# Attention's product with V turned round, in four column tiles of 32

## Chip, cores and metric

The kernel runs on the 8 cores of one Trainium2 chip, with no exchange between them. Each core takes 2048 of the 16384 tokens as its queries and the 8192 tokens of its batch as keys. The metric is the time on the device, in microseconds, of the slowest core.

## The reference

```python
xn = layernorm(x)                                   # x: 2 x 8192 x 1024, float32
q, k, v = xn @ Wq + bq, xn @ Wk + bk, xn @ Wv + bv  # 16 heads of 64
attn = softmax(q @ k.T / 8)                         # over all 8192 keys
y = xn + (attn @ v) @ Wo + bo
a = (y - mean(y)) * rsqrt(var(y) + 1e-3) * gamma + beta
p, e = top2(softmax(xn @ gate_w))                   # 8 experts, p renormalised
f = sum_e p_e * ((silu(xn @ Wg[e]) * (xn @ Wu[e])) @ Wd[e])
out = x + a + f
```

## The kernel before

The 16 heads are worked in 8 pairs (`NP`). A pair has 4 blocks of 512 queries (`NQB`) and 64 chunks of 128 keys (`KC`), one *step* for each, so 256 steps a pair (`STEPS`) and 2048 in all (`NSTEP`). A step g of TensorE's program is:

- `scores(g)`, L902: two matmuls, one per head, 64 rows of K^T stationary (row tiles at 0 and 64), 512 queries moving, into one half of psA. Two halves alternate, so step g waits for the exponential of g-2.
- `times_v(g-2)`, L920: for each head four matmuls with 128x128 exponentials as the stationary operand and 65 moving columns, 64 of V and one of ones, into psB. So the context comes out with queries on the partitions and its denominator is the 65th column.
- `prepare(g)`, L839, L843 and L848: K, Q and V projections of the *next* pair, spread by `side_work` as units of one 512-column matmul (K, Q) or four 128-column ones in two halves (V). A pair has 16 x (8 + 8) + 4 x 8 = 288 units over 256 steps. The second pair's are fitted into the last 144 steps of the first.

ScalarE runs one exponential a step, 128x1024 from psA to `pt` (L1106, four slots). VectorE moves projections out of psK (L1187, L1193) and psV (L1231), and at the end of each block of 64 steps `finish_block` copies psB to `cx` (L1486, L1487), takes the reciprocals of the denominators (L1492) and writes the normalised context to `ctxb` (L1499), queries on the partitions. TensorE leaves out the product in the step behind a block's end and does two in the next (`products`, `turns`), waiting for `v_cx`.

The first 128 steps (`A_STEPS`) are different: they run while x is still loaded, normalised and turned, 512 keys at a time, in groups of eight steps that alternate between two query blocks, and `sum_group` (L1473 to L1477) adds each group to `cx`. From step 112 (`PREP_AT`) on, the normalisation is over.

In the last pair no projections are left. From its second block on `early_tile` puts the output projection of the 16 query tiles beside the steps, one tile in 15 steps: TensorE turns the tile's context with the identity (L979, "tr", 8 matmuls), VectorE (L1532) or, for the last four tiles, ScalarE (L1133) copies it to `ctxt` ("ev"), and TensorE multiplies with Wo (L992 and L995, "wo", 18 matmuls in 11 steps). The last four tiles come behind the last step, between prepared units of the first expert block (`FIRST_FILL`, `fill_units`, L1045). Then 39 blocks of 128 tokens go through the experts (L1045 and L1078); weights arrive by DMA in rings. SyncE's and GpSimd's queues load x, weights and blocks on semaphores counted by step (`t_s`, `t_pv`) or tile (`t_ca`).

All of it is one hand-written order per engine.

## Time and profile before

| | |
|---|---|
| median of 3 runs | 3000.16 us (2991.97 to 3005.22) |
| profiled execution | 3019.15 us, span of its slowest core 3017.6 us |
| spans of the eight cores | 2965.6 to 3017.6 us |
| granted TensorE clock, mean | 0.990 to 0.995 of full |
| TensorE matmuls | 2868.7 us busy (95%), 38146 instructions |
| TensorE weight loads | 1792.2 us (59%) |
| ScalarE | 2116.5 us (70%), exponentials 1924.8 of it |
| VectorE | 662.5 us (22%) |
| product with V (L920) | 855.0 us busy in 16384 matmuls |
| scores (L902) | 803.4 us busy in 4096 matmuls |

All rows are of the slowest core, core 3. Busy times of matmuls overlap and include modelled ends, so a group's busy time is not what it costs. What one kind of work costs is the distance from its start to the next kind's start. The step counts in the program (one exponential each) give the length of a stage: a stretch that holds n exponentials is n steps.

### The profile page before, as it was taken

What the parts mean: (1) busy time and instruction counts of PE and PEld (TensorE: products, weight loads), DVE (VectorE), ACT (ScalarE), POOL (GpSimd) and SP (SyncE); (2) the same over time, 40 slices, a digit from 0 to 9 for tenths busy, and PEclk for the clock granted to TensorE, in tenths of its full rate; (3) what the DMA queues carried; (4) which work ended last, traced back from release to release, by engine and by line L of the source; (5) the groups of instructions that cost most, each with busy time, mean ns of one, the idle gap of its engine ahead of it and who ended that gap; (6) DMA issues with size and microseconds to landing.
All of it is one profiled execution on the core that took longest, in us unless ns stands there. A gap on an engine that the chain in (4) does not pass through costs nothing.

```text
span 3017.6 us, 91213 instructions; the slowest of 8 cores (2965.6 to 3017.6 us)
## 1 busy us (share of the span) xinstructions
PE 2868.7 (95%) x38146; PEld 1792.2 (59%) x38146; DVE 662.5 (22%) x1137; ACT 2116.5 (70%) x2318; POOL 628.3 (21%) x651
## 2 busy tenths in 40 slices
PE   5899999999999999999999998999999999999998
PEld 3555555555555555555555554444677777877876
DVE  6773111111111111111111111255411111111111
ACT  5889999999999999999999999999111111111111
POOL 3771000010011000100000001023433333333332
PEclk9999999999999999999999999999999999999999
DMA  8875556675666656666675564022377367367361
GB/s 237 248 230 187 197 104 138 160 149 140 153 140 156 153 127 163 150 143 134 135 158 122 129 139 155 34 72 83 106 201 203 65 167 201 68 165 200 71 166 14
DMA packets 136393, 434.85 MB, mean 144 GB/s; under 512 B 77056, under 2 KB 77264, under 8 KB 103744
## 3 DMA queue, kind: packets, MB, share of 16 engines
q0 software_dynamic: 67888, 264.64, 37.7%
q1 hardware_dynamic: 68112, 164.38, 18.7%
q8 instruction: 319, 5.23, 0.7%
q14 instruction: 74, 0.61, 0.1%
HBM read 852.55 MB, written 169.66 MB: 339 GB/s over the span
## 4 chain that ended last, share of the span: by engine, by line
PE 81%; ACT 9%; DMA 5%; issue 3%; DVE 1%; POOL 0%; another core or an unknown queue 0%; SPq 0%; POOLq 0%; ACTq 0%; DVEq 0%
PE psB L920 20%; PE psA L902 19%; PE psA L1045 16%; ACT pt L1106 9%; PE psK L839 7%; PE psV L848 6%; PE psB L1078 4%; DMA ringd<-wsc,widx 3%; PE psK L1078 2%; PE psV L1078 2%; PE psK L843 2%; PE psK L848 1%; PE psK L992 1%; DMA ringu<-wsc,widx 1%; DMA xst<-x 1%
## 5 line engine op out<-in xcount | busy, mean ns | idle before, releaser
L1106 ACT ACTIVATE pt<-psA 128x1024 bf16<-128x1024 f32 x2048 | 1924.8, 1047 | 86.5 <-PE psA L902 61.9
L920 PEld LDWEIGHTS psB<-vx,pt 128*128 128x128 bf16 x16384 | 612.2, 98 | 466.2 <-issue 466.0
L920 PE MATMUL psB<-vx,pt 128*128 128x65 bf16 x16384 | 855.0, 195 | 9.0 <-issue 7.3
L902 PE MATMUL psA<-qt,kt 64*128 64x512 bf16 x4096 | 803.4, 387 | 39.3 <-ACT pt L1106 37.3
L1045 PE MATMUL psA<-xtb,ringu 128*128 128x128 bf16 x9984 | 581.5, 220 | 24.0 <-issue 14.5
L1045 PEld LDWEIGHTS psA<-xtb,ringu 128*128 128x128 bf16 x9984 | 568.3, 98 | 47.7 <-issue 31.8
L902 PEld LDWEIGHTS psA<-qt,kt 64*128 64x128 bf16 x4096 | 203.7, 92 | 466.6 <-issue 381.6
L1146 ACT ACTIVATE silb<-psA 128x512 f32<-128x512 f32 x156 | 93.2, 597 | 486.4 <-PE psA L1045 481.0
L839 PE MATMUL psK<-xnTs,wqkv 128*128 128x512 bf16 x1024 | 359.1, 384 | 1.6 <-DVE vx L1231 1.0
L848 PE MATMUL psV<-wqkv,xnTs 128*128 128x128 bf16 x3584 | 326.8, 219 | 3.5 <-issue 3.5
L738 POOL DMA_INDIRECT ringu<-wsc,widx x156 | 158.3, 1015 | 343.3 <-PE psA L1045 319.9
L848 PEld LDWEIGHTS psV<-wqkv,xnTs 128*128 128x128 bf16 x3584 | 215.3, 98 | 6.1 <-issue 5.4
L1625 DVE TENSOR_TENSOR hidb<-silb,psA 128x512 bf16<-128x512 f32 x156 | 107.3, 688 | 491.0 <-ACT silb L1146 491.0
L1187 DVE TENSOR_SCALAR kt<-psK,bkr 128x512 bf16<-128x512 f32 x112 | 84.1, 751 | 571.1 <-PE psK L839 571.1
L1231 DVE TENSOR_TENSOR vx<-psV,bvr 128x512 bf16<-128x512 f32 x112 | 77.7, 694 | 537.6 <-PE psV L848 537.6
L722 POOL DMA_DIRECT2D wsc<-gate_up x64 | 34.3, 536 | 751.3 <-PE psA L902 750.9
L1078 PE MATMUL psB<-ringd,hidb 128*128 128x512 bf16 x640 | 143.6, 382 | 7.9 <-DMA ringd<-wsc,widx 5.9
L1078 PE MATMUL psK<-ringd,hidb 128*128 128x512 bf16 x304 | 116.2, 382 | 5.3 <-DMA ringd<-wsc,widx 5.3
L738 POOL DMA_INDIRECT ringd<-wsc,widx x78 | 77.2, 989 | 207.6 <-PE psV L1078 87.4
L1078 PE MATMUL psV<-ringd,hidb 128*128 128x512 bf16 x304 | 116.2, 382 | 0.0
L1169 ACT ACTIVATE yst<-psB,slots 128x512 f32<-128x512 f32 x20 | 13.8, 688 | 137.6 <-PE psB L1078 137.6
L1078 PEld LDWEIGHTS psB<-ringd,hidb 128*128 128x128 bf16 x640 | 62.0, 99 | 80.8 <-issue 11.7
(187 smaller groups left out, 1427.1 us busy)
## 6 DMA issues: line engine op xcount, KB each, us to landing
xnTs<-xnT SPq DMA_DIRECT2D x91, 1024.0 KB
wsc<-gate_up POOLq DMA_DIRECT2D x64, 1024.0 KB, 9.1
xst<-x SPq DMA_DIRECT2D x64, 512.0 KB, 7.9
wsc<-down POOLq DMA_DIRECT2D x32, 1024.0 KB, 8.8
xnT<-xnTs SPq DMA_DIRECT2D x16, 1024.0 KB, 7.9
xs<-zero POOLq DMA_DIRECT2D x13, 792.0 KB, 4.4
xre<-x SPq DMA_DIRECT2D x16, 512.0 KB
out<-outst POOLq DMA_DIRECT2D x16, 512.0 KB, 3.0
```

What stands on the lines that cost most here:

```text
L738: E.indirect_dma_start(out=piece(pc), out_offset=None, in_=d_wsc, in_offset=bass.IndirectOffsetOnAxis(ap=widx[:, b * NPIECE + pc:b * NPIEC ...
L839: return E.matmul(psK[:], weights(p, 1)[:, c * 128:(c + 1) * 128], chunk3(m)[:, c, :], start=(c == 0), stop=(c == DC - 1))
L848: return E.matmul(ps[:, j * 128:(j + 1) * 128], chunk3(m)[:, c, j * 128:(j + 1) * 128], weights(p, 2)[:, c * 128:(c + 1) * 128], start=(j ...
L902: mm = E.matmul(psA[:, o:o + 512], kt[p % 2][hh * 64:hh * 64 + 64, kc * 128:(kc + 1) * 128], qt_[p % 2][hh * 64:hh * 64 + 64, qb * 512:(qb ...
L920: mm = E.matmul(psB[:, hh * 512 + j * 65:hh * 512 + j * 65 + 65], pt[:, po:po + 128], vx[p % 2][:, vo:vo + 65], start=(group_start(g) and ...
L1045: mm = E.matmul(psA[:, o:o + BT], ringu[:, wo:wo + 128], xtb[:, xo:xo + BT], start=(s == 0 and q % 2 == 0 and c == 0), stop=(s == 1 and q ...
L1078: mm = E.matmul(acc[(b % 2) * 2 + dh], hidb[:, ho:ho + BT], ringd[:, wo:wo + 512], start=(fc == 0), stop=(fc == FC - 1))
L1106: E.activation(pt[:, (g % 4) * 1024:(g % 4 + 1) * 1024], psA[:, (g % 2) * 1024:(g % 2 + 1) * 1024], AF.Exp, bias=EXP_BIAS, scale=0.125).th ...
L1146: E.activation(silb[:, (n % 2) * 512:(n % 2 + 1) * 512], psA[:, (n % 2) * 1024:(n % 2) * 1024 + 512], AF.Silu).then_inc(a_sil, 1)
L1187: E.tensor_scalar(out=kt[p % 2][:, c * 512:(c + 1) * 512], in0=psK[:], scalar1=bkr[:, p:p + 1], scalar2=None, op0=ALU.add).then_inc(v_k, 1)
L1231: E.tensor_tensor(out=v_chunk(p, c), in0=ps[:].rearrange("p (j h o) -> p j h o", j=4, h=2), in1=bvr[:, (p % 2) * 128:(p % 2 + 1) * 128].re ...
L1625: E.tensor_mul(hidb[:, ho:ho + 512], silb[:, (n % 2) * 512:(n % 2 + 1) * 512], psA[:, (n % 2) * 1024 + 512:(n % 2) * 1024 + 1024]).then_in ...
```

## The change

The product with V is turned round. V is now the stationary operand, 128 keys by 32 columns, and the exponentials stream, 512 queries: four matmuls a step, each in its own column tile (two for each head), each writing 32 partitions of psB's first bank. The context thus comes out turned, features on the partitions and queries along the row, as the output projection wants it, and "tr", "ev", `ctxt` and their semaphores go. The denominators come from 32 columns of ones (`ones32`) against the same exponentials: in every odd step four more matmuls of 512 columns, in which column tiles 0 and 2 take the even step's keys and 1 and 3 the odd step's, into psB's second bank. V's tiles lose their 65th column. VectorE copies both banks (`take_block`), and spread over the steps behind a block (`FINISH`) it swaps the halves of the sums between partitions, adds them, and per query tile takes a full 128x128 reciprocal and multiplies. `v_ct` counts tiles, not blocks. The wait for the sums' bank is a second semaphore, `v_dn`. Waits on `t_ca` become waits on `t_wa`, the end of a half of the output projection. `FIRST_FILL` goes from 12 to 20. The core of the diff:

```diff
--- before.py
+++ after.py
-PE_TAIL = tail_events([(("tr", 0), 0), (("tr", 1), 2)] + [(("wo", i), 4 + i * 11 // 18) for i in range(18)])
-DVE_TAIL = tail_events([(("ev", 0), 1), (("ev", 1), 3), (("xn", 0), 5), (("y", 0), 9), (("y", 1), 15),
+PE_TAIL = tail_events([(("wo", i), 4 + i * 11 // 18) for i in range(18)])
+DVE_TAIL = tail_events([(("xn", 0), 5), (("y", 0), 9), (("y", 1), 15),
                         (("norm", 0), 19), (("out", 0), 25)])
-ACT_TAIL = tail_events([(("ev", 0), 1), (("ev", 1), 3), (("xn", 0), 5)])
-
-
-FIRST_FILL, FILL_STEPS = 12, 64
+ACT_TAIL = tail_events([(("xn", 0), 5)])
+
+
+def finish_events():
+
+    parts = [("swap", 0, 1), ("swap", 1, 2), ("add", 0, 3)] + [("tile", i, 5 + 2 * i) for i in range(4)]
+    at = {}
+    for n in range(NP * NQB - 1):
+        start = A_STEPS + 32 + 16 * n if n < 2 else A_STEPS + KC * (n - 1) + 1
+        for what, i, off in parts:
+            at.setdefault(start + off, []).append((what, n, i))
+    return at
+
+
+FINISH = finish_events()
+
+
+FIRST_FILL, FILL_STEPS = 20, 64
...
+            def key_sums(g):
+
+                if g == 1:
+                    E.wait_ge(v_one, 1)
+                if group_start(g - 1) and g > 1:
+                    E.wait_ge(v_dn, group_of(g))
+                for gg in (g - 1, g):
+                    for hh in range(2):
+                        j = 2 * hh + gg % 2
+                        po = (gg % 4) * 1024 + hh * 512
+                        mm = E.matmul(psB[32 * j:32 * j + 32, 512:1024], ones32[:], pt[:, po:po + 512],
+                                      start=group_start(g - 1), stop=group_end(g), tile_position=(0, 32 * j))
+                return mm
+
             def times_v(g):
                 p, _, kc = where(g)
                 E.wait_ge(a_exp, g + 1)
...
                 elif g % STEPS == 0:
                     E.wait_ge(v_v, NCH * (p + 1))
                 for hh in range(2):
-                    for j in range(4):
-                        po = (g % 4) * 1024 + hh * 512 + j * 128
-                        vo = (kc * 2 + hh) * 65
-                        mm = E.matmul(psB[:, hh * 512 + j * 65:hh * 512 + j * 65 + 65], pt[:, po:po + 128],
-                                      vx[p % 2][:, vo:vo + 65], start=(group_start(g) and j == 0),
-                                      stop=(group_end(g) and j == 3))
+                    po = (g % 4) * 1024 + hh * 512
+                    for j in (2 * hh, 2 * hh + 1):
+                        vo = kc * 128 + j * 32
+                        mm = E.matmul(psB[32 * j:32 * j + 32, 0:512], vx[p % 2][:, vo:vo + 32], pt[:, po:po + 512],
+                                      start=group_start(g), stop=group_end(g), tile_position=(0, 32 * j))
+                if g % 2:
+                    mm = key_sums(g)
                 mm.then_inc(t_pv, 1)
...
             def early_tile(t, what, i):
 
-                half = i if what == "tr" else i // 9
+                half = i // 9
                 ps = psK if half == 0 else psV
-                if what == "tr":
-                    if t == 0 and half == 0:
-                        E.wait_ge(v_k, gen_a(NP * NCH - 1, 0) + 1)
-                        E.wait_ge(v_v, NP * NCH)
-                    if half == 0:
-                        E.wait_ge(v_ct, (NP - 1) * NQB + t // 4 + 1)
+                if i == 0:
+                    E.wait_ge(d_wo_, 48)
+                    E.wait_ge(v_ct, (NP - 1) * TQ + t + 1)
+                if i % 9 == 0:
                     if t:
                         E.wait_ge(v_ya, 2 * t - 1 + half)
-                    for c in range(4):
-                        cc = half * 4 + c
-                        mm = E.matmul(ps[:, c * 128:(c + 1) * 128],
-                                      ctxb[:, t * D + cc * 128:t * D + (cc + 1) * 128], idn[:],
-                                      start=(c == 0), stop=(c == 3))
-                    mm.then_inc(t_ca, 1)
-                    return
-                if i == 0:
-                    E.wait_ge(d_wo_, 48)
-                    if t < NE:
-                        E.wait_ge(v_ca, 2 * t + 2)
+                    elif half == 0:
+                        E.wait_ge(v_k, gen_a(NP * NCH - 1, 0) + 1)
                     else:
-                        E.wait_ge(a_ca, 2 * (t - NE) + 2)
+                        E.wait_ge(v_v, NP * NCH)
                 if i % 9 < 8:
                     c = i % 9
-                    E.matmul(ps[:], ctxt[:, (t % 2) * D + c * 128:(t % 2) * D + (c + 1) * 128],
+                    E.matmul(ps[:], ctxb[:, t * D + c * 128:t * D + (c + 1) * 128],
                              wob[:, c * D + half * 512:c * D + half * 512 + 512], start=(c == 0), stop=False)
                 else:
                     E.matmul(ps[:], onesb[:], bob[:, half * 512:half * 512 + 512],
...
 
                 E.wait_ge(t_pv, SLOTS * (n + 1))
-                co = (n % 2) * 520
-                if n >= 2:
+                co = (n % 2) * 512
+                if n < 2:
+                    E.tensor_copy(cx[:, co:co + 512], psB[:, 0:512]).then_inc(v_cx, 1)
+                    E.tensor_copy(dn[:, co:co + 512], psB[:, 512:1024]).then_inc(v_dn, 1)
+                else:
                     E.wait_ge(v_cx, n - 1)
-                if n < 2:
-                    E.tensor_copy(cx[:, co:co + 260], psB[:, 0:260])
-                    E.tensor_copy(cx[:, co + 260:co + 520], psB[:, 512:772]).then_inc(v_cx, 1)
+                    E.wait_ge(v_dn, n - 1)
+                    E.tensor_tensor(out=cx[:, co:co + 512], in0=cx[:, co:co + 512], in1=psB[:, 0:512],
+                                    op=ALU.add).then_inc(v_cx, 1)
+                    E.tensor_tensor(out=dn[:, co:co + 512], in0=dn[:, co:co + 512], in1=psB[:, 512:1024],
+                                    op=ALU.add).then_inc(v_dn, 1)
+
+            def take_block(n):
+
+                co = (n % 2) * 512
+                E.wait_ge(v_ct, 4 * (n - 1))
+                E.wait_ge(t_pv, KC * (n + 1))
+                E.tensor_copy(cx[:, co:co + 512], psB[:, 0:512]).then_inc(v_cx, 1)
+                E.tensor_copy(dn[:, co:co + 512], psB[:, 512:1024]).then_inc(v_dn, 1)
+
+            def finish_block(what, n, i):
+
+                p, qb = n // NQB, n % NQB
+                co = (n % 2) * 512
+                if what == "swap":
+                    if i == 0:
+                        E.wait_ge(v_cx, max(n + A_GROUPS - 1, A_GROUPS))
+                        E.wait_ge(v_dn, max(n + A_GROUPS - 1, A_GROUPS))
+                        E.wait_ge(v_ct, 4 * n)
+                    lo, hi = 64 * i, 64 * i + 32
+                    E.tensor_copy(rden[lo:lo + 32, :], dn[hi:hi + 32, co:co + 512])
+                    E.tensor_copy(rden[hi:hi + 32, :], dn[lo:lo + 32, co:co + 512]).then_inc(v_sw, 1)
+                elif what == "add":
+                    E.wait_ge(v_sw, 2 * n + 2)
+                    E.tensor_tensor(out=rden[:], in0=rden[:], in1=dn[:, co:co + 512], op=ALU.add).then_inc(v_su, 1)
                 else:
-                    E.tensor_tensor(out=cx[:, co:co + 260], in0=cx[:, co:co + 260], in1=psB[:, 0:260], op=ALU.add)
-                    E.tensor_tensor(out=cx[:, co + 260:co + 520], in0=cx[:, co + 260:co + 520],
-                                    in1=psB[:, 512:772], op=ALU.add).then_inc(v_cx, 1)
-
-            def finish_block(n):
-
-                p, qb = n // NQB, n % NQB
-                co = (n % 2) * 520
-                if n >= 2:
-                    E.wait_ge(t_pv, KC * (n + 1))
-                    E.tensor_copy(cx[:, co:co + 260], psB[:, 0:260])
-                    E.tensor_copy(cx[:, co + 260:co + 520], psB[:, 512:772]).then_inc(v_cx, 1)
-                E.wait_ge(v_cx, max(n + A_GROUPS - 1, A_GROUPS))
-                if n == 1:
-                    E.wait_ge(v_ct, 1)
-                cx3 = cx[:, co:co + 520].rearrange("p (i o) -> p i o", o=65)
-                E.reciprocal(rden[:], cx3[:, :, 64]).then_inc(v_rd, 1)
-                E.wait_ge(v_rd, n + 1)
-                if n == 0:
-                    E.wait_ge(d_xn, 16)
-                for hh in range(2):
-                    dst = ctxb[:].rearrange("p (t n) -> p t n", t=TQ)[:, 4 * qb:4 * qb + 4,
-                                                                      p * 128 + hh * 64:p * 128 + hh * 64 + 64]
-                    op = E.tensor_tensor(out=dst, in0=cx3[:, 4 * hh:4 * hh + 4, 0:64],
-                                         in1=rden[:, 4 * hh:4 * hh + 4].unsqueeze(2).to_broadcast([128, 4, 64]),
-                                         op=ALU.mult)
-                op.then_inc(v_ct, 1)
+                    q = slice(i * 128, i * 128 + 128)
+                    t = 4 * qb + i
+                    E.wait_ge(v_su, n + 1)
+                    E.reciprocal(rden[:, q], rden[:, q]).then_inc(v_rd, 1)
+                    E.wait_ge(v_rd, 4 * n + i + 1)
+                    if n == 0:
+                        E.wait_ge(d_xn, 16)
+                    E.tensor_tensor(out=ctxb[:, t * D + p * 128:t * D + (p + 1) * 128],
+                                    in0=cx[:, co + i * 128:co + (i + 1) * 128], in1=rden[:, q],
+                                    op=ALU.mult).then_inc(v_ct, 1)
...
-            finish_block(NP * NQB - 1)
+            last = NP * NQB - 1
+            take_block(last)
+            finish_block("swap", last, 0)
+            finish_block("swap", last, 1)
+            finish_block("add", last, 0)
+            for i in range(4):
+                finish_block("tile", last, i)
```

## Rows read from the trace of the kernel before

**Rows 1.** The page, busy tenths in 40 slices, and the granted clock of TensorE

```profile
PE   5899999999999999999999998999999999999998
...
ACT  5889999999999999999999999999111111111111
...
PEclk9999999999999999999999999999999999999999
```

**Rows 2.** Windows: PE, PEld, DVE, ACT, POOL busy (count); PEclk, DMA share, GB/s

```profile
core 3: us, PE busy (x) PEld busy (x) DVE busy (x) ACT busy (x) POOL busy (x), PEclk, DMA share, GB/s
56.00:104.00 48.00, 41.42 (x554) 25.69 (x550) 31.47 (x63) 32.73 (x33) 24.68 (x18) 0.96 0.70 211
104.00:235.00 131.00, 120.09 (x1630) 74.15 (x1629) 96.49 (x195) 115.20 (x119) 91.51 (x65) 0.99 0.81 251
235.00:395.00 160.00, 159.84 (x2109) 86.81 (x2105) 39.11 (x96) 146.60 (x144) 13.17 (x21) 1.00 0.47 162
395.00:1850.00 1455.00, 1428.26 (x19383) 779.59 (x19383) 199.54 (x344) 1420.87 (x1536) 108.44 (x180) 0.99 0.63 140
1850.00:1915.00 65.00, 50.48 (x662) 28.57 (x662) 2.43 (x6) 60.52 (x67) 9.82 (x8) 0.95 0.45 163
1915.00:2104.00 189.00, 183.55 (x2232) 87.58 (x2230) 91.43 (x129) 183.95 (x193) 48.91 (x43) 1.00 0.21 70
2104.00:2170.00 66.00, 58.52 (x658) 43.54 (x659) 36.78 (x47) 15.42 (x22) 34.91 (x31) 0.95 0.35 125
2170.00:3017.60 847.60, 803.39 (x10686) 650.25 (x10685) 130.99 (x187) 115.14 (x187) 279.55 (x257) 0.99 0.54 136
```

**Rows 3.** Timeline of ScalarE: start, length (us), instructions merged, their count

```profile
1719.56 6.55 ACT L1106 ACTIVATE pt<-psA 128x1024 bf16<-128x1024 f32 x7
```

**Rows 4.** Timeline, all engines, from 1700.52: start, length, engine, line, idle before

```profile
1700.52 0.10 PEld L902 LDWEIGHTS psA<-qt,kt 64*128 64x128 bf16 x2 [0.24 <-issue]
1700.52 0.39 PE L902 MATMUL psA<-qt,kt 64*128 64x512 bf16 x2
1700.84 0.30 PEld L920 LDWEIGHTS psB<-vx,pt 128*128 128x128 bf16 x8 [0.23 <-issue]
1700.84 0.42 PE L920 MATMUL psB<-vx,pt 128*128 128x65 bf16 x8
1701.07 0.10 PEld L843 LDWEIGHTS psK<-xnTs,wqkv 128*128 128x128 bf16 x1
1701.10 0.38 PE L843 MATMUL psK<-xnTs,wqkv 128*128 128x512 bf16 x1
1701.40 0.10 PEld L902 LDWEIGHTS psA<-qt,kt 64*128 64x128 bf16 x2 [0.24 <-issue]
1701.41 0.39 PE L902 MATMUL psA<-qt,kt 64*128 64x512 bf16 x2
1701.72 0.30 PEld L920 LDWEIGHTS psB<-vx,pt 128*128 128x128 bf16 x8 [0.23 <-issue]
1701.73 0.42 PE L920 MATMUL psB<-vx,pt 128*128 128x65 bf16 x8
1701.95 0.13 PEld L843 LDWEIGHTS psK<-xnTs,wqkv 128*128 128x128 bf16 x2
1701.99 0.59 PE L843 MATMUL psK<-xnTs,wqkv 128*128 128x512 bf16 x2
1702.51 0.10 PEld L902 LDWEIGHTS psA<-qt,kt 64*128 64x128 bf16 x2 [0.42 <-issue]
1702.52 0.39 PE L902 MATMUL psA<-qt,kt 64*128 64x512 bf16 x2
```

**Rows 5.** Timeline in the first stage of projections, V's beside the scores

```profile
250.28 0.39 PE L902 MATMUL psA<-qt,kt 64*128 64x512 bf16 x2
...
250.60 0.42 PE L920 MATMUL psB<-vx,pt 128*128 128x65 bf16 x8
...
250.86 0.61 PE L848 MATMUL psV<-wqkv,xnTs 128*128 128x128 bf16 x8
...
251.40 0.39 PE L902 MATMUL psA<-qt,kt 64*128 64x512 bf16 x2
```

**Rows 6.** Timeline in the last pair, output projection beside the scores

```profile
2008.93 0.39 PE L902 MATMUL psA<-qt,kt 64*128 64x512 bf16 x2
...
2009.25 0.42 PE L920 MATMUL psB<-vx,pt 128*128 128x65 bf16 x8
...
2009.51 0.59 PE L992 MATMUL psV<-wob,ctxt 128*128 128x512 bf16 x2
...
2010.04 0.39 PE L902 MATMUL psA<-qt,kt 64*128 64x512 bf16 x2
```

**Rows 7.** Groups of TensorE from 1915 to 2104: turning matmuls

```profile
L979 PE MATMUL psV<-idn,ctxb 128*128 128x128 bf16 x48 | 4.6, 219 | 0.0
L979 PE MATMUL psK<-idn,ctxb 128*128 128x128 bf16 x48 | 4.6, 219 | 0.0
```

**Rows 8.** Groups from 1000 to 1200: VectorE (busy, mean ns, idle before)

```profile
L1187 DVE TENSOR_SCALAR kt<-psK,bkr 128x512 bf16<-128x512 f32 x14 | 10.5, 751 | 75.0 <-PE psK L839 75.0
...
L1231 DVE TENSOR_TENSOR vx<-psV,bvr 128x512 bf16<-128x512 f32 x14 | 9.7, 694 | 76.2 <-PE psV L848 76.2
...
L1499 DVE TENSOR_TENSOR ctxb<-cx,rden 128x256 bf16<-128x256 f32 x8 | 3.1, 423 | 0.4
...
L1486 DVE COPY cx<-psB 128x260 f32<-128x260 f32 x4 | 1.7, 428 | 3.4 <-PE psB L920 3.4
```

**Rows 9.** Timeline behind the last exponential: the last block, then its first tile

```profile
2104.92 0.43 DVE L1486 COPY cx<-psB 128x260 f32<-128x260 f32 x1 [5.14 <-PE psB L920]
2105.27 0.42 DVE L1487 COPY cx<-psB 128x260 f32<-128x260 f32 x1
2105.79 0.20 DVE L1492 RECIPROCAL rden<-cx 128x8 f32<-128x8 f32 x1
...
2106.10 0.76 DVE L1499 TENSOR_TENSOR ctxb<-cx,rden 128x256 bf16<-128x256 f32 x2
...
2111.42 0.59 ACT L1133 ACTIVATE ctxt<-psK 128x512 bf16<-128x512 f32 x1
...
2112.65 0.59 PE L992 MATMUL psK<-wob,ctxt 128*128 128x512 bf16 x2 [2.25 <-ACT ctxt L1133]
```

More of the change, by code:

```diff
@@ L434, in build_program @@
         t_pv = sem("t_pv")
-        t_ca = sem("t_ca")
         t_wa = sem("t_wa")
@@ L1126, in prog_scalar, with late_tile @@
                 exponential(g)
-            def late_tile(t, what, half):
+            def late_tile(t):
                 i = t % 2
-                if what == "ev":
-                    E.wait_ge(t_ca, 2 * t + half + 1)
-                    E.wait_ge(t_wa, 2 * (t - 1))
-                    E.activation(ctxt[:, i * D + half * 512:i * D + half * 512 + 512],
-                                 (psK if half == 0 else psV)[:], AF.Copy).then_inc(a_ca, 1)
-                else:
-                    E.wait_ge(d_o[i], 16 * (t // 2 + 1))
-                    E.wait_ge(v_out, t - 1)
-                    E.activation(yf[:, i * D:(i + 1) * D], xre[:, i * D:(i + 1) * D], AF.Identity,
-                                 bias=nmr[:, t:t + 1], scale=rstd[:, t:t + 1]).then_inc(a_xf, 1)
+                E.wait_ge(d_o[i], 16 * (t // 2 + 1))
+                E.wait_ge(v_out, t - 1)
+                E.activation(yf[:, i * D:(i + 1) * D], xre[:, i * D:(i + 1) * D], AF.Identity,
+                             bias=nmr[:, t:t + 1], scale=rstd[:, t:t + 1]).then_inc(a_xf, 1)
             def silu(b, u):
@@ L1152, in prog_scalar @@
                     if t >= NE:
-                        late_tile(t, *what)
+                        late_tile(t)
                 for k in (fill_units(v) if v < FILL_STEPS else ()):
@@ L1529, in early_tile @@
                 y = yf[:, i * D:(i + 1) * D]
-                if what == "ev":
-                    E.wait_ge(t_ca, 2 * t + half + 1)
-                    E.tensor_copy(ctxt[:, i * D + half * 512:i * D + half * 512 + 512], ps[:]).then_inc(v_ca, 1)
-                elif what == "xn":
+                if what == "xn":
                     E.wait_ge(d_o[i], 16 * (t // 2 + 1))
@@ L1603, in prog_vector @@
                 elif group_end(g - 2):
-                    finish_block((g - 2) // KC)
-                if g == A_STEPS + 32:
-                    finish_block(0)
-                    finish_block(1)
+                    take_block((g - 2) // KC)
+                for what, n, i in FINISH.get(g, ()):
+                    finish_block(what, n, i)
                 if g < NSTEP - STEPS:
@@ L1629, in prog_vector @@
                 for what, t in DVE_TAIL.get(NSTEP + v, ()):
-                    if t < NE or what[0] not in ("ev", "xn"):
+                    if t < NE or what[0] != "xn":
                         early_tile(t, *what)
```

31 lines of the change are left out of this document (17 added, 14 removed).

## The prediction

> **What bounds the kernel now.** I read the slices first. From the fourth slice to the twenty-seventh both TensorE and ScalarE stand at 8 or 9 tenths and the granted clock is near full; behind that TensorE alone is full [rows 1]. A full TensorE row does not say that the engine is the bound, since the ends of matmuls are modelled, so I went on to stretches cut where the exponentials count out whole stages [rows 2]: 144 steps take 160 us (1.111 each), then 1536 steps take 1455 us (0.947), then the last pair's 67 and 193 steps take 65 and 189 us (0.97 and 0.98). In the 1536 steps ScalarE is busy 1420.9 of 1455 us, 0.925 per step, and seven exponentials in a row take 6.55 us with the last one's tail [rows 3]. So its floor is about 0.92 a step, and nothing of the change touches it.
>
> Next, what TensorE needs for a step, read from starts in the timeline, as the next start is real where an end is modelled [rows 4]. In an ordinary step scores start at 1700.52, the product with V at 1700.84 (0.32 later), the projection's matmul at 1701.10 (0.26 later), the next scores at 1701.41 (0.31 later): 0.89 us. The step from 1701.41 to 1702.52 has two projection matmuls and takes 1.11; the second unit costs 0.215 to 0.22. With V's projection instead the two units end with the scores at 251.40, 0.54 behind their start, and the step takes 1.12 [rows 5]. Two facts carry the whole forecast. A 512-column matmul that is followed by one of the same shape costs 0.215; where the shape of the tiling changes, another 0.10 is lost (0.31 behind the projection, 0.32 behind the scores). And the two scores matmuls, in different row tiles, take one 0.215 between them, not two: together they last 0.39, where a single projection matmul lasts 0.38.
>
> A pair has 288 projection units over 256 steps, 1.125 a step. So TensorE needs 0.89 + 0.125 x 0.215 = 0.917, ScalarE 0.92: the two are level, and the measured 0.947 is what they cost together. In the 144 steps ahead of them there are two units a step: 1.105 by this sum, 1.111 measured. The sum holds within 1 per cent, so anything added to TensorE's step adds to the time almost in full.
>
> **The product with V.** Removed: eight loads of 128 columns and eight 65-column matmuls, 0.26 a step [rows 4]. Added: four loads of 32 columns and four matmuls that each stream 512 columns; and in every second step four more for the sums of keys. No row shows a column tile. The nearest is the pair of row tiles in the scores: 0.32 from their start to that of another shape, loads and emptying included. I take this for the four column tiles, and 0.215 for the four sums, which have the same shape: 0.32 + 0.215/2 = 0.4275 a step on average. The change of shape now comes three times a step rather than twice: 0.10 of it is the difference between 0.215 and this 0.32. So a step costs 0.4275 - 0.26 = 0.167 us more. Bounds: below, if the engine did not empty at either end of the column tiles, their set is 0.215 + 0.107 = 0.32 and the scores fall to 0.215; above, if tiles do not overlap at all, 4 x 0.215 a set.
>
> The Trainium skill (TensorEngine Tiling, Key Properties) says that changing the tiling mode drains the engine while tiles of one mode work in parallel; the 0.10 us at each change in [rows 4] agrees, for row tiles. Its page TensorE: Matmul & The Clock Gate (Part 3, Measured speedup) has three column tiles of 512 columns at 2.38 times; by that, as an estimate, a set of four would cost some 4 x 0.215 / 3.2 = 0.27 rather than 0.215, +0.055 a set, and no row here shows a column tile.
>
> **Stage by stage.** (a) The 1536 steps: 0.917 + 0.167 = 1.084; with the 0.6 per cent by which measured steps exceed the sum (1.111 for 1.105), 1.0905. 1536 x 1.0905 = 1675, less 1455 = +220. ScalarE, at 0.92, falls behind TensorE and hides nothing any more. (b) The 144 steps: TensorE is already the bound, +0.167 x 144 = +24. (c) The first 112 steps with normalisation beside them: TensorE is busy 41.4 of 48 and 120.1 of 131 us, VectorE 31.5 and 96.5 [rows 2]. Between nothing and 0.167 each, 0 to +19; nearer the full amount, +12. (d) The last pair, first block of queries (64 steps, no projections): scores and product are 0.32 + 0.4275 = 0.75 against ScalarE's 0.92. ScalarE goes on hiding it: 0. (e) Its other 192 steps carry the output projection, 18 matmuls per 15 steps, in 11 of them; a step with two of them takes 1.11 now [rows 6]. New TensorE need for 15 steps: 15 x 0.7475 + 18 x 0.215 + 11 x 0.10 = 16.2, and four of the steps, without such work, are held at 0.92 by ScalarE, which adds up to 0.7: 16.8 or 1.12 a step, against 189/193 = 0.98: +0.14 x 192 = +26. Gone from there are the turning matmuls, 9.2 us busy in 96 instructions [rows 7], already left out of the 16.2.
>
> (f) VectorE. Per block of 64 steps it now copies 2 x 512 columns rather than 2 x 260, at 0.69 to 0.75 for a 512-wide pass over PSUM and 0.43 for one of 260 [rows 8]: +0.6. Added are four copies of 32 partitions (no such row; between the 0.20 of the narrow reciprocal [rows 9] and 0.75), one add (0.69), four reciprocals (between 0.20 and 0.75) and four products (up to 0.43). In all some 7 us against 1.9. Cover: VectorE is busy 199.5 of 1455 us [rows 2], and the pieces are spread over a dozen steps, so none delays an evacuation of psK or psV by more than one piece. PSUM's context half is released after one 0.7 copy, where two copies of 0.43 came before, and the sums' half after another 0.7, but it is wanted only in the second step of a group. 0. Without that cover it would be up to 5 us x 32 blocks. In the first 128 steps a group of eight takes 2 x 0.27 more, part of (c).
>
> (g) Behind the last exponential: VectorE's last block runs bare. Before, from 2104.92 to the end of the products at 2106.86, 1.9 us, and then turning, copying and the output projection at 2112.65 [rows 9]. After, some 5 to 6 us to the first tile, with 20 rather than 12 prepared units (8 x 0.22 more TensorE work ahead of it), but the turning, its ScalarE copies (0.59 each) and one hand-over per tile are gone. -6 to +5; I take -2. The expert stage of 850 us is not touched. Waits moved on SP and GpSimd (the block loads now behind the output projection of tiles 0 to 2) release long before their loads are used: 0.
>
> Sum: 220 + 24 + 12 + 0 + 26 + 0 - 2 = +280 on the profiled execution's 3019.15 (span 3017.6). That run lies 0.6 per cent above the median of 3000.16, so +280 makes 3299 of the profiled execution and 3280 of the median, which is the forecast.
>
> **Rivals.**
> 1. Loads in the way. The four loads of a set run one behind the other rather than side by side. In the product with V now, load and matmul come every 0.26/8 = 0.033 [rows 4]; three more such loads ahead of each set are 0.10 a step: 0.10 x 1900 steps = +190, 3470. The scores' two loads, 0.10 us together as a single one is [rows 4], speak against it. The Trainium skill (TensorEngine Tiling, Restrictions and Gotchas) says that column tiling excludes Fast Weight Load, which leans towards this rival; no row shows a column tile's load.
> 2. Cheap exit. Only row tiles need the engine emptied, so the projection follows the column tiles as it followed the product with V. 0.10 less a step: 0.32 + 0.3225 + 0.242 + 0.10 = 0.98, 1536 x (0.986 - 0.947) = +60, (b) +10, (c) +5, (e) +10: +85, 3085. In [rows 4] every loss touches the scores, so the rows cannot exclude it.
> 3. No overlap. If four column tiles run one after another, a set costs 0.86 + 0.10 and sums 0.43 a step: +1.13 a step over 1900 steps, some 5200. If two of four overlap, 0.32 a step over the forecast, some 3890. Against it: the row tiles overlap fully.
> 4. Faster. The emptying disappears on both sides of the column tiles, tiled shapes following each other freely: scores 0.215, set 0.3225, projections 0.242, way back 0.10, in all 0.88. TensorE would fall under ScalarE's 0.92, and the 1536 steps would come at 0.925, -34; (b) -7, (c) -5, (e) -10: -56, 2944. It decides as soon as the set with its changes costs under 0.29 a step, where the forecast has 0.43. Against it: 0.32 behind the scores in every step.
> 5. The change does not do what it says: fewer weight loads bring nothing if TensorE stays level with ScalarE, the time within 0.5 per cent. This needs a set of 0.29.
>
> **How the numbers follow.** Forecast 0.56, rival 1 0.14, rival 2 0.11, rival 3 0.12, rival 4 0.04, rival 5 0.03. The time is the forecast's, 3280. The range takes in forecast and rivals 1 and 2, 81 in 100: 3080 to 3480. Slower by over 0.5 per cent (about what a measurement of this kernel can tell from none): 0.56 + 0.14 + 0.11 + 0.12 = 0.93; within 0.03; faster 0.04.
>
> **What would show it.** In the timeline of the changed kernel: four 512-column matmuls into psB starting within some 10 ns, 0.32 to the projection in even steps, 0.53 in odd ones, and 1.0 to 1.2 us a step in the middle; ScalarE with idle time released by the scores in each step; the 1536 steps in about 1675 us. Starts 0.03 apart or more show rival 1, 0.215 apart rival 3; a projection 0.22 behind the last set rival 2. Wrong altogether if ScalarE still has no idle time.

## The result and the profile after

The changed kernel takes 3338 us (median of ten runs, lowest 3331) against 3004 before: ratio 1.110, 95% interval 1.106 to 1.113. Forecast were 3280 and a range of 3080 to 3480. Executions in which a whole die ran at a lower clock than the other are in these two medians, and in no other comparison here. The profiled execution's span is 3339.5 us, 321.9 more than before.

The page's slices of the changed kernel, as [rows 1] of before:

```profile
PE   5999999999999999999999999999989999999998
...
ACT  4887789988898988889999999898821111111111
```

ScalarE, at 9 tenths through the attention before, is at 7 to 9 now, and TensorE is full. The windows of the changed kernel, cut at the exponentials of steps 0, 112, 256, 1792, 1856 and behind the last, with the columns of [rows 2] (PE, PEld, DVE, ACT, POOL; clock; DMA share; GB/s):

```profile
56.35:240.87 184.52, 175.18 (x1946) 81.74 (x1944) 134.57 (x256) 147.82 (x150) 116.04 (x82) 1.00 0.76 233
240.87:428.50 187.63, 187.45 (x1828) 67.76 (x1824) 59.56 (x126) 147.05 (x144) 13.23 (x21) 1.00 0.40 138
428.50:2140.74 1712.24, 1706.69 (x16324) 575.75 (x16320) 358.38 (x585) 1541.66 (x1536) 108.47 (x180) 1.00 0.63 119
2140.74:2204.70 63.96, 54.55 (x516) 15.21 (x512) 8.82 (x16) 59.29 (x64) 9.82 (x8) 0.95 0.50 165
2204.70:2430.31 225.61, 212.64 (x1758) 55.70 (x1758) 96.32 (x135) 189.44 (x193) 48.93 (x43) 0.98 0.18 58
```

| stage | before | after | more | forecast |
|---|---|---|---|---|
| (c) first 112 steps | 178 | 184.5 | +6 | +12 |
| (b) 144 steps | 160 | 187.6 | +27 | +24 |
| (a) 1536 steps | 1455 | 1712.2 | +257 | +220 |
| (d) last pair, first block | 64 | 64.0 | 0 | 0 |
| (e) its other 192 steps | 189.5 | 225.6 | +36 | +26 |
| (g) behind the last exponential | 913 | 909 | -4 | -2 |

The cuts of [rows 2] go through exponentials, and each of these counts in both windows: its 113, 67 and 193 steps are 112, 64 and 192, as in the table. The prediction took the counts as steps, so the 0.97 and 0.98 a step that it has for the last pair were 1.00 and 0.99, which moves (e) by under 1 us. The 1536 steps now cost 1.115 each. ScalarE is busy for 1.004 a step in them, more than its 0.925 of before, because fewer of its exponentials overlap at their ends: two take 2.00 us in the timeline below, where seven took 6.55 [rows 3]. What it waits for stands in the waits of the changed kernel (engine, line, for whom: us in total, times, longest):

```profile
ACT pt L1127 <- PE psA L918: 281.0, 1183, 4.5
...
PE psK L1012 <- DVE ctxb L1527: 7.6, 2, 3.8
```

Before, the first of these waits came to 61.9 us. One step and the next in the timeline of the changed kernel, to be held against [rows 4]; L918 is the scores, L950 the product with V, L933 the sums of keys, L864 the projection of V:

```profile
1200.47 0.39 PE L918 MATMUL psA<-qt,kt 64*128 64x512 bf16 x2
1200.79 0.10 PEld L950 LDWEIGHTS psB<-pt,vx 128*32 128x32 bf16 x4 [0.23 <-issue]
1200.79 0.40 PE L950 MATMUL psB<-pt,vx 128*32 128x512 bf16 x4
1200.96 2.00 ACT L1127 ACTIVATE pt<-psA 128x1024 bf16<-128x1024 f32 x2 [0.17 <-PE psA L918]
...
1201.12 0.40 PE L864 MATMUL psV<-wqkv,xnTs 128*128 128x128 bf16 x4
...
1201.45 0.39 PE L918 MATMUL psA<-qt,kt 64*128 64x512 bf16 x2
...
1201.77 0.40 PE L950 MATMUL psB<-pt,vx 128*32 128x512 bf16 x4
...
1202.00 0.39 PE L933 MATMUL psB<-pt,ones 128*32 128x512 bf16 x4
...
1202.32 0.40 PE L864 MATMUL psV<-wqkv,xnTs 128*128 128x128 bf16 x4
...
1202.65 0.39 PE L918 MATMUL psA<-qt,kt 64*128 64x512 bf16 x2
```

The four matmuls into psB last 0.40 us together, with their four loads in 0.10; in the odd step the four against the ones start 0.23 behind them. The step from 1200.47 to 1201.45 takes 0.98, that from 1201.45 to 1202.65 1.20. Three times a step some 0.1 us goes by on top of the 0.215 of one pass of 512 columns: scores to product 0.32, product to projection 0.33, projection to scores 0.33.

### The profile page after: what moved, and what is told of

Its sections match the earlier page's. It is cut to its first block, busy times and chain, and to the rows that moved or that the text cites. A ratio compares the mean times of both kernels' runs of the same rounds, so it can differ in the third digit from the quotient of the medians.

```text
span 3339.5 us, 83409 instructions; the slowest of 8 cores (3294.4 to 3339.5 us)
## 1 busy us (share of the span) xinstructions
PE 3220.8 (96%) x33922; PEld 1506.2 (45%) x33922; DVE 866.9 (26%) x1432; ACT 2237.5 (67%) x2310; POOL 628.5 (19%) x651
## 4 chain that ended last, share of the span: by engine, by line
PE 89%; DMA 4%; ACT 3%; issue 2%; DVE 1%; another core or an unknown queue 0%; POOL 0%; SPq 0%; POOLq 0%; DVEq 0%; ACTq 0%
PE psA L918 19%; PE psB L950 19%; PE psA L1065 14%; PE psK L855 9%; PE psV L864 8%; PE psB L933 6%; PE psB L1099 4%; DMA ringd<-wsc,widx 3%; ACT pt L1127 3%; PE psK L859 2%; PE psK L1099 2%; PE psV L1099 2%; PE psK L1012 1%; PE psV L1012 1%; PE psK L864 1%
## 5 line engine op out<-in xcount | busy, mean ns | idle before, releaser
L1127 ACT ACTIVATE pt<-psA 128x1024 bf16<-128x1024 f32 x2048 | 2050.0, 1029 | 287.5 <-PE psA L918 281.0
L918 PE MATMUL psA<-qt,kt 64*128 64x512 bf16 x4096 | 800.4, 387 | 20.9 <-ACT pt L1127 18.9
L950 PE MATMUL psB<-pt,vx 128*32 128x512 bf16 x8192 | 812.1, 390 | 0.2
L950 PEld LDWEIGHTS psB<-pt,vx 128*32 128x32 bf16 x8192 | 206.8, 93 | 455.3 <-issue 455.3
L918 PEld LDWEIGHTS psA<-qt,kt 64*128 64x128 bf16 x4096 | 199.6, 92 | 468.8 <-issue 387.2
L933 PE MATMUL psB<-pt,ones 128*32 128x512 bf16 x4096 | 399.8, 380 | 0.0
L864 PE MATMUL psV<-wqkv,xnTs 128*128 128x128 bf16 x3584 | 332.0, 221 | 0.8 <-issue 0.8
L864 PEld LDWEIGHTS psV<-wqkv,xnTs 128*128 128x128 bf16 x3584 | 202.4, 97 | 246.8 <-issue 246.1
L855 PEld LDWEIGHTS psK<-xnTs,wqkv 128*128 128x128 bf16 x1024 | 84.3, 96 | 256.0 <-issue 254.6
L1523 DVE RECIPROCAL rden<-rden 128x128 f32<-128x128 f32 x128 | 121.2, 947 | 3.2 <-issue 0.2
```

Of the source, the lines that this page charges most:

```text
L855: return E.matmul(psK[:], weights(p, 1)[:, c * 128:(c + 1) * 128], chunk3(m)[:, c, :], start=(c == 0), stop=(c == DC - 1))
L864: return E.matmul(ps[:, j * 128:(j + 1) * 128], chunk3(m)[:, c, j * 128:(j + 1) * 128], weights(p, 2)[:, c * 128:(c + 1) * 128], start=(j ...
L918: mm = E.matmul(psA[:, o:o + 512], kt[p % 2][hh * 64:hh * 64 + 64, kc * 128:(kc + 1) * 128], qt_[p % 2][hh * 64:hh * 64 + 64, qb * 512:(qb ...
L933: mm = E.matmul(psB[32 * j:32 * j + 32, 512:1024], ones32[:], pt[:, po:po + 512], start=group_start(g - 1), stop=group_end(g), tile_positi ...
L950: mm = E.matmul(psB[32 * j:32 * j + 32, 0:512], vx[p % 2][:, vo:vo + 32], pt[:, po:po + 512], start=group_start(g), stop=group_end(g), til ...
L1127: E.activation(pt[:, (g % 4) * 1024:(g % 4 + 1) * 1024], psA[:, (g % 2) * 1024:(g % 2 + 1) * 1024], AF.Exp, bias=EXP_BIAS, scale=0.125).th ...
```

## Experiments

Theory A is the prediction's: TensorE sets the step, and a step costs the columns it streams one after the other plus some 0.11 us at each change of tile shape (0.10 in the prediction). Its rivals are a chain of waits in which TensorE is only full by appearance (B), a third change that is free (C), a loss only between whole, row and column tiling (D), and, for the last pair, a wait on VectorE that the prediction had at nothing (E).

### The sums left out but for the end of a group

```diff
-                if g % 2:
+                if group_end(g):
                     mm = key_sums(g)
```

In `key_sums` the wait for the sums' bank then stands in every call but the first, and a call starts and ends its own sum.

> The changed kernel with the four matmuls against the ones left out of all odd steps but the last of each group (31 of 32 in a block of 64 steps), so the denominators are those of two steps alone. Theory A (TensorE sets the step; a set of column tiles costs 0.33 us with its change of shape, the sums 0.215 every second step): the 1536 steps fall from 1.115 to 1.01 us each, 1712 to about 1550 us, the whole from 3338 to about 3140. The sums' second bank of PSUM and their copies stay. Theory B (the step is set by the chain scores, exponential, product, in which TensorE only waits): the steps stay within 0.02 us of 1.115, the whole at 3300 to 3338.

Measured: 3140 us. The window of its 1536 steps, same columns:

```profile
409.52:1960.78 1551.26, 1545.70 (x13348) 559.68 (x13344) 356.30 (x585) 1501.92 (x1536) 108.47 (x180) 1.00 0.60 131
```

1551 us, 1.010 a step: 0.105 less, 31 of 32 times 0.108. The time of the columns that TensorE no longer streams comes back in full, so B falls: the sums alone are 161 of the 257 us in stage (a).

### The product without tiles

```diff
+                if group_start(g) and g:
+                    E.wait_ge(v_dn, group_of(g))
...
-                    for j in (2 * hh, 2 * hh + 1):
-                        vo = kc * 128 + j * 32
-                        mm = E.matmul(psB[32 * j:32 * j + 32, 0:512], vx[p % 2][:, vo:vo + 32], pt[:, po:po + 512],
-                                      start=group_start(g), stop=group_end(g), tile_position=(0, 32 * j))
-                if g % 2:
-                    mm = key_sums(g)
+                    mm = E.matmul(psB[:, hh * 512:hh * 512 + 512], vx[p % 2][:, kc * 128:kc * 128 + 128],
+                                  pt[:, po:po + 512], start=group_start(g), stop=group_end(g))
```

> As the run with few sums, but without any sums, and the product with V in one tiling of 128 x 128: V of both heads (128 columns) stationary, the exponentials of each head streamed once, two matmuls of 512 columns a step, one after the other. Half of what they write is not wanted, so the context is wrong. Theory A (a change of tiling costs about 0.11 us, and this kernel has two changes a step, not three): the set costs 0.43 and nothing is lost between it and the projections, 0.10 more than the 0.33 of the column tiles; the 1536 steps take about 1550 + 150 = 1700 us, the whole 3320. Theory C (the third change is free, and 0.215 is what column tiles save): 0.215 more a step, 1880 us and 3500.

Measured: 3332 us. First its window, then a step of its timeline:

```profile
429.83:2134.60 1704.77, 1671.85 (x9981) 645.20 (x10176) 358.53 (x585) 1570.32 (x1536) 108.52 (x180) 1.00 0.72 119
```

```profile
1201.84 0.39 PE L918 MATMUL psA<-qt,kt 64*128 64x512 bf16 x2
...
1202.16 0.61 PE L950 MATMUL psB<-pt,vx 128*128 128x512 bf16 x2
...
1202.60 0.39 PE L864 MATMUL psV<-wqkv,xnTs 128*128 128x128 bf16 x4
...
1202.92 0.39 PE L918 MATMUL psA<-qt,kt 64*128 64x512 bf16 x2
```

1705 us, 0.100 a step over the run with few sums. (Some of its matmul records are missing from the trace, 9981 of them against 10176 loads, so its busy time reads too low.) The set is 0.44 from its start to the projection's, twice 0.215 and nothing else: behind it the shape does not change, and nothing is lost. Two matmuls one after the other thus cost only 0.10 more than four side by side, because the column tiles add a change. C, which had 1880, falls. Without that change the tiles would have saved 0.44 - 0.23 = 0.21, as 0.23 is the distance between two sets of one shape in the changed kernel.

### Tiles of 64 for the product, of 32 for the sums

```diff
-                    for j in (2 * hh, 2 * hh + 1):
-                        vo = kc * 128 + j * 32
-                        mm = E.matmul(psB[32 * j:32 * j + 32, 0:512], vx[p % 2][:, vo:vo + 32], pt[:, po:po + 512],
-                                      start=group_start(g), stop=group_end(g), tile_position=(0, 32 * j))
+                    vo = kc * 128 + hh * 64
+                    mm = E.matmul(psB[64 * hh:64 * hh + 64, 0:512], vx[p % 2][:, vo:vo + 64], pt[:, po:po + 512],
+                                  start=group_start(g), stop=group_end(g), tile_position=(0, 64 * hh))
```

> The changed kernel with the product with V in two column tiles of 64 (one per head, two matmuls of 512 columns) and the sums still in four tiles of 32. Theory A (each change of tile shape empties the engine, also one from 128 x 64 to 128 x 32): even steps stay at 0.33 from the set to the projection, odd ones take 0.11 more; 0.055 a step, the whole about 3440. Theory D (only changes between whole, row and column tiling cost): as the changed kernel, 3338 within 10 us.

Measured: 3454 us, 116 more than with tiles of 32 (forecast 102). An odd step of its timeline (L949 is the product):

```profile
1200.92 0.39 PE L918 MATMUL psA<-qt,kt 64*128 64x512 bf16 x2
...
1201.24 0.41 PE L949 MATMUL psB<-pt,vx 128*64 128x512 bf16 x2
...
1201.58 0.40 PE L933 MATMUL psB<-pt,ones 128*32 128x512 bf16 x4
...
1201.91 0.40 PE L864 MATMUL psV<-wqkv,xnTs 128*128 128x128 bf16 x4
...
1202.24 0.39 PE L918 MATMUL psA<-qt,kt 64*128 64x512 bf16 x2
```

Product to sums now 0.34, where the changed kernel had 0.23 between two sets of one shape; sums to projection 0.33. So going from 128x64 to 128x32, both column tiling, costs the same 0.1 us, and D falls. (A set of 64-wide tiles also takes 0.01 more than one of 32-wide ones, so the 1536 steps are 98 us longer on core 7 and not 84.) The Trainium skill (TensorEngine Tiling, Key Properties) says that changing the tiling mode drains the engine and changing the tile does not; the 0.34 and the 0.23 agree with both halves.

### Two products at a time, then two projections at a time

The first run has the first hunk, the second run both:

```diff
-                if turns(g - 1):
+                if g % 2 and g > 2:
                     times_v(g - 3)
-                if g >= 2 and not turns(g):
                     times_v(g - 2)
...
-                if g < NSTEP - STEPS:
+                if g < NSTEP - STEPS and g % 2 == 0:
                     prepare(g)
+                    prepare(g + 1)
```

> The changed kernel with the same matmuls in another order: the products with V of two steps are done together in the odd step, with the sums, and none in the even step. So a pair of steps has five changes of tiling in place of six. Theory A: 0.055 us less a step, the 1536 steps 1712 to about 1625 us, the whole about 3236. Theory B (chain of waits): the product comes a step later and the chain grows, 3338 or more.

> The changed kernel with the products of two steps together in the odd step, as in the run before, and with the projections of both steps together in the even step. So a pair of steps has four changes of tiling in place of six: scores, projections, scores, products and sums. Theory A: 0.11 us less a step than the changed kernel, 1.00 to 1.01 in the 1536 steps, 1540 to 1550 us in place of 1712, the whole about 3135; ScalarE at 0.92 is still not the bound. Theory B (only the fewer waits helped the run before, not the fewer changes): about as that run, 3236.

Measured: 3236 us for the first; 3143 to 3160 us for the second, a ratio to the kernel before of 1.053 (1.049 to 1.058). The windows of the 1536 steps, all on core 7: the changed kernel, then the two runs.

```profile
430.36:2136.34 1705.98, 1705.98 (x16324) 575.43 (x16320) 358.51 (x585) 1543.34 (x1536) 108.46 (x180) 1.00 0.57 119
```

```profile
422.92:2046.22 1623.30, 1621.88 (x16320) 579.08 (x16319) 356.75 (x585) 1488.79 (x1536) 108.45 (x180) 1.00 0.57 126
```

```profile
416.28:1957.43 1541.15, 1539.98 (x16320) 554.84 (x16318) 356.31 (x584) 1506.30 (x1536) 108.44 (x180) 1.00 0.58 132
```

1706, 1623 and 1541 us: with the same matmuls, 83 us for half a change less a step and 82 for the next half, 0.054 a step each. That is 0.107 us for one change. A pair of steps of the second (timeline):

```profile
1199.81 0.39 PE L918 MATMUL psA<-qt,kt 64*128 64x512 bf16 x2
...
1200.13 0.62 PE L950 MATMUL psB<-pt,vx 128*32 128x512 bf16 x8
...
1200.58 0.39 PE L933 MATMUL psB<-pt,ones 128*32 128x512 bf16 x4
...
1200.90 0.39 PE L918 MATMUL psA<-qt,kt 64*128 64x512 bf16 x2
...
1201.22 0.60 PE L855 MATMUL psK<-xnTs,wqkv 128*128 128x512 bf16 x2
...
1201.76 0.39 PE L918 MATMUL psA<-qt,kt 64*128 64x512 bf16 x2
```

1.95 us from 1199.81 to 1201.76, four changes.

### All four in one tile

```diff
-                        mm = E.matmul(psB[32 * j:32 * j + 32, 0:512], vx[p % 2][:, vo:vo + 32], pt[:, po:po + 512],
-                                      start=group_start(g), stop=group_end(g), tile_position=(0, 32 * j))
+                        k = j if group_start(g) or group_end(g) else 0
+                        mm = E.matmul(psB[32 * k:32 * k + 32, 0:512], vx[p % 2][:, vo:vo + 32], pt[:, po:po + 512],
+                                      start=group_start(g), stop=group_end(g), tile_position=(0, 32 * k))
```

> The changed kernel with the four matmuls of the product with V all in column tile 0, but for the first and the last step of each group; the same columns stream, but the four can't run side by side, and the context is wrong. If it is the overlap of column tiles that keeps a set at 0.33, a set now costs 4 x 0.215 + 0.11 = 0.97, 0.64 more a step: about +1190 us, 4500 to 4550. If the set's cost were loads and hand-overs, it would stay near 3338.

Measured: 4547 us. A step of its timeline (L951 is the product):

```profile
1501.25 0.39 PE L918 MATMUL psA<-qt,kt 64*128 64x512 bf16 x2
...
1501.57 1.04 PE L951 MATMUL psB<-pt,vx 128*32 128x512 bf16 x4
...
1502.54 0.39 PE L855 MATMUL psK<-xnTs,wqkv 128*128 128x512 bf16 x1
```

0.97 from the product's start to the projection's, as expected, against 0.33: the four tiles do run side by side, whole. This is the set that rival 3 of the prediction had feared; no part of its price is in the changed kernel.

### The tail four steps later

```diff
-TAIL_AT, TAIL_WIN = 4, 15
+TAIL_AT, TAIL_WIN = 8, 15
```

In the timeline of the changed kernel, at the first tile of the last pair's third block, VectorE and TensorE's first output matmul:

```profile
2280.80 0.69 DVE L1518 TENSOR_TENSOR rden<-rden,dn 128x512 f32<-128x512 f32 x1
...
2281.41 0.69 DVE L1535 BATCH_NORM_STATS2 stats<-yf 128x6 f32<-128x512 f32 x1
...
2283.18 1.28 DVE L1541 SCALAR_TENSOR_TENSOR yf<-yf,mv,gamr 128x1024 f32<-128x1024 f32 x1 [0.17 <-DVE mv L1538]
...
2284.38 0.95 DVE L1523 RECIPROCAL rden<-rden 128x128 f32<-128x128 f32 x1
2284.86 2.33 POOL L776 TENSOR_TENSOR outst<-xre,betr 128x1024 f32<-128x1024 f32 x1
2285.43 1.92 DVE L1527 TENSOR_TENSOR ctxb<-cx,rden 128x128 bf16<-128x128 f32 x1
...
2287.60 1.01 PE L1012 MATMUL psK<-wob,ctxb 128*128 128x512 bf16 x2 [3.82 <-DVE ctxb L1527]
```

From 2280.80 on VectorE has, in its order, the add of the sums, the norm of the tile before (L1535 to L1541), the reciprocal (0.95) and the product (1.92, beside GpSimd's L776, where it takes 0.29 at other times). TensorE stands for 3.82 us, twice, and its matmuls behind the pause are the slower ones: 1.01 for two, with a mean granted clock of 0.55 from 2287.6 to 2291, so mostly the lower level, 1.2 GHz. The stage's mean is 0.98.

> The changed kernel with the output projection's tiles begun four steps later behind each block of the last pair (8 in place of 4). Theory E (in the last pair TensorE waits at the first tile of a block for VectorE's normalisation, 3.8 us at each of two blocks): both waits go and the last 192 steps take 215 to 217 us in place of 224, the whole 3328 to 3332. Rival (those steps are long only because of what TensorE has to stream): the waits move, the time stays at 3338 or grows by the four steps put behind the end, up to 3 us.

Measured: 3318 us, one execution. Its last 193 steps:

```profile
2196.52:2409.18 212.66, 207.52 (x1752) 55.12 (x1752) 95.89 (x135) 188.44 (x193) 48.38 (x42) 1.00 0.18 59
```

212.7 in place of 225.6, and no wait of TensorE on L1527 is left; the same edit takes the two-and-two order from 222.0 to 208.3 us. E holds, at 13 us rather than 8: 7.6 are the two waits, and the granted clock of the stage goes from 0.98 to 1.00. The shorter stage stands on all eight cores, 212.5 us where it took 225.4 to 226.9, and cores 4 and 5, the quickest in both runs, take 3280 and 3281 us in all in place of 3294 and 3295. The other 6 of the 20 us between 3338 and 3318 are within what executions differ by.

### Both orders and the later tail

> Both edits together, two products and two steps' projections at a time and the tail four steps later. Theory A and E: the gains add, 3135 - 8 = about 3127. It does not come below the kernel before, 3004, since TensorE's step of 1.00 us still lies over ScalarE's 0.92.

Measured: 3133 to 3138 us, a ratio to the kernel before of 1.048 (1.045 to 1.051); slower than it by some 140 us, where 123 was expected.

### The sums mostly on VectorE

On top of the last kernel VectorE adds four steps' exponentials (`pair_sum`, new), and TensorE takes them against the ones every eighth step. ScalarE's exponential waits until the additions have read the slot that it overwrites (`v_pr`). In part:

```diff
+                    E.tensor_tensor(out=two[:], in0=a, in1=b, op=ALU.add).then_inc(v_pr, 1)
+                    E.wait_ge(v_pr, r + 1)
+                    E.tensor_tensor(out=quad(k), in0=quad(k), in1=two[:], op=ALU.add).then_inc(v_qs, 1)
...
-                if g % 2:
-                    mm = key_sums(g)
+                elif group_end(g):
+                    mm = quad_sums(s // 8)
+                elif s % 8 == 1 and s // 8 % 8:
+                    mm = quad_sums(s // 8 - 1)
```

> The reordered kernel with the later tail, and from step 128 to the last pair the exponentials of four steps added up by VectorE in bfloat16 before they go against the ones, so TensorE has four such matmuls in eight steps where it had sixteen. Theory A: 0.081 us less a step than that kernel, 1.005 to 0.92 to 0.94, where ScalarE's 0.92 becomes the other bound; the 1536 steps take 1415 to 1450 us in place of 1544, the whole 3020 to 3040. Rival (VectorE, with 0.75 more additions a step, is late and holds up ScalarE's next exponential or TensorE's sums): the steps stay at 0.97 or more, the whole above 3070, with waits of TensorE or ScalarE on VectorE's sums in the trace. To beat the kernel before, 3004, it would have to come under 0.92 a step.

Measured: 3151 us. The window of the 1536 steps and, from 500 to 1800 us, who waited for whom:

```profile
406.59:1966.52 1559.93, 1453.20 (x14016) 514.18 (x14014) 1114.97 (x1736) 1442.43 (x1537) 114.90 (x180) 1.00 0.71 131
```

```profile
ACT pt L1157 <- DVE quads L1536: 51.2, 52, 1.4
...
PE psB L955 <- DVE quads L1542: 14.2, 20, 0.7
...
ACT pt L1157 <- DVE two L1540: 7.8, 22, 0.7
```

The rival won: 1560 us, no better than the 1544 without it. ScalarE waits for VectorE's additions (L1536, L1540 are `pair_sum`), and so does TensorE. By the starts of the exponentials, averaged over the 24 blocks, steps 1, 3, 5, 7 and 11 of a block take 1.94, 1.79, 1.38, 2.39 and 1.74 us and nearly all others 0.90 to 1.08. That is where the finishing of the last block, with its four reciprocals, stands in VectorE's order. The next run spreads it. It also takes the last four steps of a block against the ones as two sums of two, which the lines here leave out:

```diff
         for what, i, off in parts:
+            if 2 <= n < (NP - 1) * NQB:
+                off = {"swap": 1 + 3 * i, "add": 9, "tile": 14 + 12 * i}[what]
             at.setdefault(start + off, []).append((what, n, i))
```

> The run before, whose steps were at 0.93 us but for the first fourteen of each block, where VectorE's reciprocals stood in front of its additions and cost some 6 us a block. Now the finishing of a block is spread over its 64 steps (a tile every twelfth), and the last four steps of a block go against the ones as two sums of two rather than one of four. If VectorE's order was the cause, the loss falls from 6 to about 1 us a block: the 1536 steps take 1440 to 1460 us in place of 1560, the whole 3030 to 3045. If VectorE's load as such was the cause, the loss only spreads, and the 1536 steps stay above 1530. Still not under the kernel before, 3004, as the last pair (207 us against 188) and the first 256 steps (351 against 339) keep their loss.

Measured: 3066 us, a ratio to the kernel before of 1.020 (1.015 to 1.024).

```profile
405.30:1885.04 1479.74, 1451.94 (x14064) 513.45 (x14062) 1093.73 (x1712) 1434.40 (x1537) 115.23 (x180) 1.00 0.68 138
```

1480 us, 0.963 a step. VectorE's order was the larger cause (80 of some 110 us, with the second edit in them, which no run has by itself), but 20 to 40 us more than expected remain: steps 1 and 3 of a block still take 1.36 and 1.75, 1.3 us over 0.90 together, 31 us in 24 blocks. This is the best of the turned kernels. It is 2% slower than the kernel before and none of them beats it.

## Why the prediction was right, and where it missed

- *What bounds.* Right. TensorE and ScalarE were level, and the addition to TensorE's step came through nearly whole: few sums, fewer changes and one tile each moved the time by what TensorE's sum says.
- *The set of column tiles, 0.32 as for the row tiles, and 0.215 for the sums.* Right in kind, short in size. Measured 0.33 and 0.22; and the projection behind it, taken as 0.31 to the next scores for K [rows 4], costs 0.32 here for K and 0.33 for V, for which it was 0.32 before (medians of the starts in the 1536 steps). In the timeline its first load now starts with its first matmul, where before it stood 0.03 ahead of it, under the product's end [rows 4]. All this is 0.03 a step: the step's sum of 1.084 should have been 1.11. That is what cores 4 to 7 show, 1706 us for the 1536 steps, in which core 7's TensorE is busy throughout (1440 to 1446 us before). Core 3, which the forecast was made for, has 6 us more, in eight pauses of 0.2 to 1.1 us. Together they are the 37 us missed in (a); with 3 in (b) they make most of the 42 us between the forecast +280 and the measured +322.
- *(c).* +6 for +12, inside the 0 to +19 given. TensorE is busy 175.2 of the 184.5 us, so part of the addition went into its idle time.
- *(d).* Right: 64 us, ScalarE hides scores and product.
- *(e) and (f).* This step failed. The prediction put VectorE's work at nothing because its busy share was 14%, and looked for its cover only beside psK and psV. In the last pair it is TensorE's first output matmul of a block that waits for it. (e) came to +36 for +26, and the later tail gave 13 back: with it the stage is at +23, near the +26 of TensorE's sum. The prices were short as well. Groups of VectorE in the 1536 steps of the changed kernel:

```profile
L1523 DVE RECIPROCAL rden<-rden 128x128 f32<-128x128 f32 x96 | 90.9, 947 | 2.7 <-issue 0.2
...
L1527 DVE TENSOR_TENSOR ctxb<-cx,rden 128x128 bf16<-128x128 f32 x96 | 28.0, 292 | 10.3 <-DVE rden L1523 0.5
L1515 DVE COPY rden<-dn 32x512 f32<-32x512 f32 x48 | 20.1, 419 | 0.6
...
L1518 DVE TENSOR_TENSOR rden<-rden,dn 128x512 f32<-128x512 f32 x24 | 16.6, 693 | 2.5
L1501 DVE COPY cx<-psB 128x512 f32<-128x512 f32 x24 | 16.6, 692 | 27.6 <-PE psB L933 27.6
```

  A reciprocal of 128 columns is 0.95 us, above the range of 0.20 to 0.75 that was read off an 8-column row, and a block costs 2 x 0.69 + 4 x 0.42 + 0.69 + 4 x (0.95 + 0.29) = 8.7 us, not 7.
- *(g).* -4 for -2, which no run here can tell apart: behind the last exponential core 3 takes 888 to 905 us in the runs whose code there is the changed kernel's. The turning and its copies are gone, VectorE's bare last block is longer: the first output matmul of the late tiles came at 2112.65, 8.4 us behind the end of the last exponential [rows 9], and comes at 2437.22 now, 7.1 us behind it.
- *The rivals.* Loads in the way: the four loads take 0.10 us together, and the first product matmul still comes 0.32 behind the scores, where this rival had 0.42; out. The Trainium skill (TensorEngine Tiling, Restrictions and Gotchas) excludes Fast Weight Load with column tiling. No run here separates what that costs; by the 0.33 of the set against the 0.32 of the scores it is 0.01 us at most. Cheap exit: 0.33 behind the product and the 64-wide tiles, out. No overlap: the run with one tile, out. Faster, or no change: would have needed a set of 0.29.

The old product was cheap for a reason that the weight loads hide: it streams 8 x 65 = 520 columns a step, 0.26 us with all its loads. The turned one streams 512 columns for the product and another 256 a step for the sums, and pays an extra change for doing so in tiles.

## What to carry to other kernels

Count what TensorE streams one after the other in a step, and add about 0.11 us for every place where consecutive matmuls have a different tile shape; narrow tiles are only worth it if they save more than the changes that they add, here one a step. If tiling is wanted, gather the work of several steps by shape first: here the same matmuls in another order took 165 of 1706 us off the longest stage on one core. And where a chain on an idle engine feeds the engine that is the bound, lay out the order of that chain at the point of use; its busy share says nothing of when it is done.

## What was not expected of the hardware

- A change between two column tilings (128x64 to 128x32) costs as much as one between row and whole tiling: 0.34 from one set to the next, against 0.23 where the shape stays.
- Four column tiles with four different moving streams, the sums, take 0.39 us together, as two row tiles do, and from set to set of one shape it is 0.23, where one matmul after another comes at 0.215. Their loads of 32 columns take 0.10 together.
- A float32 reciprocal is 0.95 us for 128 columns, 7.4 ns a column, where a copy of 512 takes 0.69; a copy of 32 partitions of 512 within SBUF takes 0.42.
- VectorE's 128x128 product of two SBUF tiles (L1527) takes 1.91 to 2.26 us in all 20 cases on the eight cores in which GpSimd adds two float32 tiles at the same time (L776), and at most 0.29 in the other 1004. The reciprocals beside the same instruction stay at 0.95. No run moves GpSimd's instruction away, so that it is the cause is not shown. Each of the two pauses of 3.8 us above has such a product in its chain.
